# Matmuls of zeros placed anew on TensorE in a fused audio-tower block

## What was changed

The order of the steps and all other engines are as before. `WARMERS` is a new table, with 82 fillers where there were 80. And once the first `pv` has been issued, a filler ahead of a step goes, while a group's sum stands open in `acc`, into that open bank: 375 columns, added to what is there (`start=False`), ahead of the step's waits. Between two groups, when no sum is open, it goes into the banks of the step itself as before, behind the wait for `OLD`, with 512 columns.

```diff
-WARMERS = {('xe', 0, 0): 7, ('xz', 0, 0): 15, ('y', 0): 12, ('bq',): 3, ('qk', 0): 3, ('tp', 0, 2, 0): 14,
-           ('s1', 0, 0, 2, 0, 1): 2, ('mt', 0, 0): 2, ('yt', 1, 1): 4, ('yt', 2, 1): 3, ('ot', 1): 3,
-           ('n2', 1): 3, ('fk', 0, 1): 3, ('sf', 2, 0): 3, ('o2', 0): 3}
+WARMERS = {('xe', 0, 0): 4, ('xz', 0, 0): 15, ('y', 0): 10, ('tp', 0, 2, 0): 11, ('n2', 1): 5, ('fk', 0, 1): 2,
+           ('ot', 1): 3, ('qk', 0): 2, ('bq',): 2, ('yt', 2, 1): 2, ('s1', 1, 1, 4, 0, 0): 3, ('sf', 1, 1): 3,
+           ('sf', 2, 0): 2, ('mt', 0, 0): 1, ('s1', 0, 0, 2, 0, 1): 1, ('s1', 2, 0, 2, 0, 0): 1,
+           ('s1', 0, 1, 4, 1, 0): 1, ('s1', 0, 1, 4, 0, 0): 1, ('px', 1, 1): 1, ('s2', 1, 0, 1, 0): 1,
+           ('s1', 1, 1, 5, 0, 1): 1, ('s1', 1, 1, 3, 0, 0): 1, ('s1', 1, 1, 3, 1, 0): 1, ('yt', 1, 1): 3,
+           ('s1', 1, 1, 4, 1, 0): 1, ('s2', 0, 1, 0, 2): 1, ('yt', 0, 1): 1, ('mt', 2, 1): 1, ('sf', 1, 2): 1}
...
-            accumulating = False
+            begun, bank_open = False, None
             for key in ORDER:
                 what = key[0]
-                if at(key) == 1 and what == "pv":
-                    accumulating = True
-                for n in range(0 if accumulating and in_ring(key) else WARMERS.get(key, 0)):
-                    nc.tensor.matmul(acc[:, 0:BANK], warm[:, 0:128], warm[:, :], start=True, stop=True)
+                idle = WARMERS.get(key, 0)
+                if not begun or bank_open is not None:
+                    for n in range(idle):
+                        if begun:
+                            nc.tensor.matmul(acc[:, bank_open:bank_open + HALF], warm[:, 0:128], warm[:, 0:HALF], start=False, stop=False)
+                        else:
+                            nc.tensor.matmul(acc[:, 0:BANK], warm[:, 0:128], warm[:, :], start=True, stop=True)
                 if in_ring(key):
                     d = ring(key)
                     for old in OLD[key]:
                         pe.wait_ge(*done(*last_step(old)))
-                    for n in range(WARMERS.get(key, 0) if accumulating else 0):
-                        nc.tensor.matmul(d[:, 0:BANK], warm[:, 0:128], warm[:, :], start=True, stop=True)
+                    if begun and bank_open is None:
+                        for n in range(idle):
+                            nc.tensor.matmul(d[:, 0:BANK], warm[:, 0:128], warm[:, :], start=True, stop=True)
...
                     mm.then_inc(filled[kind(key)], 1)
+                    begun, bank_open = True, (o if i < TT * u + TT - 1 else None)
```

## The program it belongs to

```python
h = tok(x)                                # conv(x @ W_in.T), silu, silu(h @ W_x.T) * silu(h @ W_z.T), @ W_out.T, normalise
h = h + attn(layernorm(h))                # 12 heads, causal softmax, projection
h = h + ffn(layernorm(h))                 # 3 experts, causal softmax, weighted by the gate, projection
```

## Baseline

| | us |
|---|---|
| the two runs shown | 212.0 and 199.25, median 205.62 |
| the profiled execution | 202.51 |
| its span, the slowest core (2) | 200.8 |
| spans of all eight cores | 200.5, 194.1, 200.8, 193.9, 195.7, 196.7, 197.1, 196.3 |
| mean granted TensorE clock of the cores | 0.935, 0.987, 0.933, 0.985, 0.989, 0.976, 0.976, 0.981 |
| busy of the span on core 2: TensorE, VectorE, ScalarE, GpSimd | 186.5, 123.8, 98.6, 53.1 |

### Profiler output for the unedited kernel

The page is one execution under the profiler, slowest core; times in us unless marked ns, Lnnn a source line. Parts: engine busy times, 40 slices in busy tenths (PEclk is TensorE's granted clock), DMA queues, the critical chain, the costliest instruction groups (busy, mean ns, idle before and its releaser), DMA issues.

```text
span 200.8 us, 3285 instructions; the slowest of 8 cores (193.9 to 200.8 us)
## 1 busy us (share of the span) xinstructions
PE 186.5 (93%) x1148; PEld 124.5 (62%) x1158; DVE 123.8 (62%) x256; ACT 98.6 (49%) x173; POOL 53.1 (26%) x82
## 2 busy tenths in 40 slices
PE   7998999799999999889799989998999989999991
PEld 2553996796868656635444667443446548577980
DVE  6289888694197985689974444945101718879421
ACT  2196943333233314643423452677883769677210
POOL 6034897333131032301302200304030240042000
PEclk9998988998999999999955558999999999999999
DMA  4997200000000000000000000000000000000001
GB/s 97 212 281 159 93 0 0 0 3 3 0 0 0 3 4 5 2 6 2 0 8 0 0 0 7 1 2 7 0 3 2 0 3 0 0 0 0 3 0 57
DMA packets 3611, 4.85 MB, mean 24 GB/s; under 512 B 550, under 2 KB 3087, under 8 KB 3596
## 3 DMA queue, kind: packets, MB, share of 16 engines
q1 hardware_dynamic: 3114, 4.23, 8.2%
q10 hardware_dynamic: 482, 0.41, 0.9%
HBM read 4.28 MB, written 0.36 MB: 23 GB/s over the span
## 4 chain that ended last, share of the span: by engine, by line
PE 76%; DVE 11%; ACT 8%; issue 3%; POOL 0%; ACTq 0%; DVEq 0%; POOLq 0%
PE ps L582 10%; PE ps L524 8%; PE ps L684 7%; PE ps L640 7%; PE ps L665 5%; PE ps L621 4%; DVE mpart L1077 4%; PE ps L609 4%; PE ps L515 4%; PE ps L747 4%; PE ps L646 4%; PE ps L556 3%; DVE cv L1009 3%; PE ps L549 3%; PE ps L726 2%
## 5 line engine op out<-in xcount | busy, mean ns | idle before, releaser
L871 ACT ACTIVATE pt<-ps 125x750 f32<-125x750 f32 (+2 forms) x42 | 31.8, 796 | 18.4 <-PE ps L665 18.1
L1077 DVE TENSOR_REDUCE mpart<-ps 125x2 f32<-125x750 f32 (+2 forms) x30 | 27.2, 937 | 9.3 <-PE ps L646 7.0
L1314 POOL TENSOR_SCALAR_AFFINE_SELECT pt<-pt 125x500 f32<-125x500 f32 x18 | 11.3, 636 | 51.4 <-ACT pt L871 51.4
L640 PE MATMUL ps<-ks,qs 64*125 64x376 f32 (+2 forms) x108 | 19.6, 400 | 2.8 <-DVE mpart L1077 1.5
L582 PE MATMUL ps<-hs,ws 128*128 128x376 f32 x108 | 19.2, 338 | 1.6 <-ACT hs L825 1.6
L684 PE MATMUL ps<-pt,vaug 125*32 125x375 f32 (+2 forms) x216 | 19.6, 454 | 0.7 <-POOL pt L1314 0.7
L582 PEld LDWEIGHTS ps<-hs,ws 128*128 128x128 f32 x108 | 18.7, 191 | 2.4 <-issue 2.4
L665 PE MATMUL ps<-qs,ks 64*125 64x376 f32 (+2 forms) x108 | 17.1, 387 | 0.8 <-ACT pt L871 0.5
L640 PEld LDWEIGHTS ps<-ks,qs 64*125 64x125 f32 x108 | 10.2, 200 | 11.5 <-DVE mpart L1077 4.2
L665 PEld LDWEIGHTS ps<-qs,ks 64*125 64x125 f32 x108 | 9.6, 202 | 10.7 <-ACT pt L871 5.2
L1009 DVE SCALAR_TENSOR_TENSOR cv<-xe,Cc,cv 128x375 f32<-128x375 f32 x12 | 13.4, 1114 | 3.8 <-ACT cv L797 3.4
(11 more groups left out here) (171 smaller groups left out, 333.3 us busy)
## 6 DMA issues: line engine op xcount, KB each, us to landing
W<-w_dram SPq DMA_DIRECT2D x3, 384.0 KB, 8.7
W<-w_dram SPq DMA_DIRECT2D x1, 744.0 KB, 16.9
R<-rows_dram SPq DMA_DIRECT2D x1, 626.5 KB
W<-w_dram SPq DMA_DIRECT2D x1, 432.0 KB, 10.6
W<-w_dram ACTq DMA_DIRECT2D x1, 288.0 KB, 4.8
W<-w_dram SPq DMA_DIRECT2D x1, 288.0 KB, 9.6
xT<-xt_dram SPq DMA_DIRECT2D x1, 282.8 KB, 6.1
xT<-xt_dram SPq DMA_DIRECT2D x1, 279.8 KB, 8.5
```

The costliest lines, as they stand in the source:

```text
L640: mm = nc.tensor.matmul(d[0:P, c:c + n + n % 2], qs[r, PAIRS * g + p + k, tile_columns(i)], ks[r, PAIRS * g + p + k, columns(HALF * v, n)] ...
L871: ins = nc.scalar.activation(heads_pt[:, n % PSLOTS, h:h + heads, a:HALF].rearrange("p (k o) c -> p o k c", o=2), ring(key)[0:P, :].rearra ...
L1077: ins = nc.vector.tensor_reduce(dst, ring(key)[0:P, :].rearrange("p (o k c) -> p o k c", o=2, k=pairs)[:, :, :, 0:n], AX.X, ALU.max)
L1314: ins = nc.gpsimd.affine_select(out=diag, in_=diag, compare_op=ALU.is_ge, fill=0.0, base=0, pattern=[[0, HG], [1, P]], channel_multiplier=-1)
```

## A guess before measuring

Clock falls at thin places of TensorE were taken to bound the slowest cores. From unfallen core 1: 194.1 - 1.32 + 0.65 + 0.45 = 193.9, plus 1.71 around the span, 195.6 us; range 194.1 to 199.2.

## Timing with the edit

New time over old: 0.979, so faster.

The changed kernel took 196.25 us (median of 11 runs, 195.4 to 196.53), the kernel before 201.95 us (median of 10 runs beside it, 199.25 to 212.08). The ratio is 0.979, with a 95% interval of 0.975 to 0.984. Runs over 1.5% above the fastest of their kernel, or with one die over 1% longer at a lower clock, are left out of every ratio here but not of the ranges; some of them hold a single long fall, others two or more cores of a die at a mean clock near 0.85, with the kernel before and the changed one alike. The forecast of 195.6 us was 0.65 us under the median, and the profiled execution took 195.78 us.

A forecast was written before the change was run, and what follows sets the result against it.

The forecast's parts named there:

- The falls: Fillers at 94 to 107 us and near 164 us end both clock falls; core 2 loses 6.7 us, core 6 3.0.
- The start: From `xe` to `mt` 0,0, 10 fillers fewer: -1.32 us, of it `xe` -0.65, `bq` -0.22, `qk` -0.05, `tp` -0.40.
- The last term: One filler fewer each at `s1` 0,0,2,0,1 and `mt` 0,0, where VectorE's reductions set the pace: 0 (to -0.22 each).
- The attention: 14 fillers more: +0.65 us; three behind waits cost 0.2 each, three others +0.05 together, those ahead of waits 0.
- the fillers in series: Rival: all new fillers lie in series and the start gives nothing back, 199.7 us; chance 0.08.
- From the second half on: From the attention's second half: +0.45 us (0 to +1.3), of it `n2` +0.23, `sf` and `px` +0.22, `yt` 0.
- What would show it: Signs: cores near 1.00 after 52 us, spans within 1 us, `xe` near 7.6 us, `sf` 1,1 as far from the end.
- this sign of being wrong: The forecast is wrong if a core without a fall takes more than 194.5 us.
- One short fall: Rival: a brief fall stays near 80 to 84 us, 1.1 to 3.0 us more, 196.7 to 198.6; chance 0.24.
- No hold of the clock: Rival: short fillers don't cure the falls, 202.3 us, or 199.0 for an execution like the lower run; chance 0.08.
- The fall that sticks: Rival: a fall beginning at 84 us lasts until near 120 and costs 12 us, 207.6; chance 0.05.
- The die at 0.81: Rival: busy cores keep the whole die at 0.81 for the 134 us after 60, +8.0 us, 203.6; chance 0.05.

The follow-up runs named there:

- c4: The changed kernel without the three attention fillers behind waits (`s1` 0,1,4,1,0, `s1` 1,1,4,1,0, `s1` 1,1,5,0,1): 194.54 us, ratio 0.969 to the kernel before.
- b1: The changed kernel without its new fillers of the attention: 196.1 us, ratio 0.987 to the kernel before; one run of four took 203.25 us.
- b2: The changed kernel with the fillers of the expert scores (`sf`, `px`) as before: 196.89 us (196.1 to 212.16), ratio 0.990 to the kernel before.
- a2: The kernel before in changed code, with only the changed fillers of the expert scores (`sf`, `px`): 201.43 us, ratio 1.007.
- a1: The kernel before in changed code, with only the new fillers of the attention: 196.82 us, ratio 0.984.
- b3: The kernel before with four fillers more at `xe` (11 for 7), everything 0.86 us later: 201.4 us, ratio 1.016.
- a4: The changed table in the code of before, all fillers from the first `pv` on behind the waits with 512 columns: 196.56 us, ratio 0.983.
- c1: The changed kernel itself, run again on a third chip as yardstick: median 195.8 us of seven runs, ratio 0.975 to the kernel before.

## Looking back

### Why the prediction was right, and which terms missed

**The falls.** Right: the fillers hold the clock, as c4 against b1 and b2 show. But I took it that each place needs its lot, and that holds only for one timetable at a time. The scores' lot alone leaves the falls near 100 us (a2), and the changed kernel without it falls at the scores (b2); yet the attention's lot alone, 1.0 us later at the scores, gave 196.82 us (a1), and without that lot three runs of four took 196.1 (b1). What I put down to luck in the earlier trace rows is in part the moment at which the thin stretch comes (a1, b3). I didn't have that, and that the scores' lot had work to do in the changed kernel was luck.

**The start.** Forecast -1.32 us. On core 1 it is -1.22: `xe` began 0.52 us earlier, 0.10 went to the stretch up to `xz` at 0.81, `qk` came 0.31 earlier in its segment (forecast 0.27), `tp` 0.51 earlier, of which 0.29 was lost again before the first `s1` (net -0.22, forecast -0.40). The 0.29 is the third tile's wait for VectorE's write, as the prediction named it, only longer than I took it; core 1:

```profile
61.52 2.55 PEld L628 LDWEIGHTS ps<-idf,stack 125*128 125x128 f32 x24 [0.30 <-DVE stack L1075]
```

The last term was mis-sized: `s1` 0,0,2,0,1 and `mt` 0,0 were put at 0, with -0.44 as the bound, and gave -0.27 on every core (13.13 to 12.87 us).

**The attention.** Here a term was off: forecast +0.65, measured +0.98. The three fillers behind waits were priced at 0.2 each; they cost 0.33. The 0.216 of the earlier trace rows is the price of a filler in a row of its own kind; alone among products of another shape it takes 0.32 us from start to start, as the timeline above shows. The 11 others cost nothing measurable, as reckoned, so the fillers in series are out.

**From the second half on.** Forecast +0.45, measured about +0.1. `n2` took 0.42 more, and `fk` 0,1 behind it 0.42 less: the two new fillers lie in a wait that the next step had anyway, ScalarE's copy, and I had given back only half. `sf` and `px` gave +0.16 (forecast +0.22), `yt` -0.06. The misses of the last two parts nearly cancel. On core 1 the terms add up to -0.1 us; the forecast was -0.2.

**What would show it.** Cores near 1.00 after 52 us: yes. Spans within 1 us: no, 2.0; the cores start `xe` between 6.4 and 7.7 us, and one die loses some 0.6 us at 0.81 up to `qk`. The first filler ahead of `xe` starts at 5.57 us on core 7 and at 6.77 on core 4; what lies between is when, on each core, the 13 fillers of the start went from one every 0.43 us to one every 0.21. Only core 1 waited for x (0.34 us), so the 0.52 us of its `xe` is not the price of three fillers alone. `xe` near 7.6: a little earlier, at 7.05 on core 5. `s1` 1,1,4,0,0 behind its fillers without idle time: yes. `sf` 1,1 as far from the end as before: 29.8 us on core 1, for 29.5. No unfallen core over 194.5: true of this execution; in three others a core of the die at 0.81 took 194.6 to 194.8, so this sign of being wrong did show, by 0.1 to 0.3 us.

**The rivals.** One short fall: by the mean clocks in none of the 96 spans, though a4 shows one (core 1, 196.1 us). No hold of the clock: out, by a1 and c4 against the kernel before. The Trainium skill ("TensorE: Matmul & The Clock Gate", section A second HAM failure mode: psum-queue depth-cycling) tells of a clock that goes down and up where TensorE idles only briefly between groups of matmuls; the falls after idle times of 0.4 to 0.7 us, and their end once the idle times are filled, agree with it. The fall that sticks: it exists, b2's lasted 41 us, in another place than I had put it, and not in the changed kernel. The die at 0.81: core 1's clock is 0.985 after 0.987, so the new table didn't add to it, and in the traces of the experiments, on other chips, the stretches at 0.81 weren't there at all (c1's cores at 0.994 and more). My price per fall was low for the long one: b2's core 7 ended 18.6 us after its unfallen core 1 (210.4 against 191.8), 0.45 us for each us at 0.50, where in the attention it was 0.33; that TensorE is the pace in the experts is my reading of it, which no run tests. The short ones were priced low too: one of 3.4 us costs 1.6 (b1), where I read 2.2 for two of them against core 1, which had itself lost some 0.6 us at 0.81.

### What to carry to other kernels

When cores with the same work differ, first look for the core whose clock never fell: it tells what the program costs, and the others tell what the falls cost. Compare kernels by segments on such cores and not by medians alone, which showed 0.3 to 0.8 of a4's 1.2 us. Put a filler where TensorE waits anyway, ahead of the wait, into an open sum or unused columns, and count its price on the path from start to start among its neighbours (0.32 us here), not from a row of fillers (0.216). With eight cores, one long fall sets the time, so a cure that leaves a thin place open pays only if that place happens to come at a harmless moment (a1 against a2 and b2); then take out the fillers that cost, as c4 did.

### What was new about the hardware

- A shift of about 1 us decided whether a thin stretch made the clock fall: at the scores TensorE was busy 3.53 or 3.54 of 4 us in the kernel before, a1 and b3 alike, on cores that hadn't fallen; four of eight cores fell there in the trace before, none in a1's, and in b3's only the three that came 1.6 us late. The Trainium skill (same page, section What's actually happening) says that the point at which the clock first rises differs from run to run with the clock gate's phase at the kernel's start; the shifts agree with such a phase. In the traces it shows as the moment at which the clock first rises, 3.9 to 7.3 us into the span: counted from there, by the clock records behind the granted clock, each of the four falls near 100 us began after 95.6 us, and those at the scores after 160.4 (twelve cores) or 163.8 (four cores). What sets the first rise no run here shows.
- Falls in the middle of the program had set lengths: 3.4, 6.8, 20.5 and 41 us by the clock records. A longer one began in a thin stretch and outlasted it, with TensorE busy for 4.00 of 4 us at 0.50.
- The busy share doesn't tell which thin stretch is harmless: core 1 of the kernel before passed both of them unfallen, b1's cores passed 2.90 of 4 us near 100 us, and one of them fell behind a stretch with 3.76.
